# Clipped offsets and their products held in PSUM while they are split into bf16 terms

### What is the reference?

```python
def _L1_conv_ref(x, w_off, b_off, w_def, b_def):
    off = conv2d(x, w_off, b_off, pad=1, dil=1)          # 32 -> 18 channels: (dy, dx) of 9 taps
    off = jnp.clip(off, -1.0, 1.0)
    return deform_conv2d(x, off, w_def, b_def, 1)
...
    w00 = (1 - ly) * (1 - lx)      # ly, lx: fractions of dy, dx
    w01 = (1 - ly) * lx
    w10 = ly * (1 - lx)
    w11 = ly * lx
...
x = x + _L1_conv_ref(_gn(x), ...)
```

### What was edited?

Two PSUM tiles of two banks each, whole[0] (clipped offsets) and whole[1] (swapped offsets, then products), take the place of the SBUF tiles z and rest; the clip and both subtractions write there. ScalarE's relu reads the plain clipped offsets and runs with the first bf16 copy; the products read the swapped offsets from PSUM. The swap writes one pair of banks instead of two in turn and waits for the products of the tile before. In VectorE's step the products move ahead of the first subtraction, and the normalised rows to the end. ScalarE does both tiles' biases at the start of a pair.

```diff
-        z = take(PX0)
-        rest = [take(PX0) for _ in range(2)]
+        whole = [banks(4, 2), banks(6, 2)]
 ...
                     def hi():
                         ac.wait_ge(ready, g * N0 + i + 1 + (1 if s else 0))
                         ac.wait_ge(stk_stored[s][u], STK0 * (g * (N0 // 2) + k + 1))
-                        ac.activation(split[s][0][u], src, ACT.Copy).then_inc(hi_ready[s], 1)
+                        if s == 0:
+                            ac.wait_ge(halves_stored[u], HLV0 * (g * (N0 // 2) + k + 1))
+                            ac.activation(pos[u], whole[0], ACT.Relu)
+                            ac.activation(neg[u], whole[0], ACT.Relu, scale=-1.0)
+                        ac.activation(split[s][0][u], whole[s], ACT.Copy).then_inc(hi_ready[s], 1)
 
                     def mid():
                         ac.wait_ge(rest_ready[s], 1 + g * N0 + i + 1)
-                        ac.activation(split[s][1][u], rest[s], ACT.Copy).then_inc(mid_ready[s], 1)
+                        ac.activation(split[s][1][u], whole[s], ACT.Copy).then_inc(mid_ready[s], 1)
 
                 def offsets(i, u):
                     ac.wait_ge(off_conv, 2 + g * N0 + i + 1)
-                    ac.wait_ge(halves_multiplied, g * N0 + i + 1)
 ...
-                def swapped_halves(i, k, u):
-                    ac.wait_ge(swapped, g * N0 + i + 1)
-                    ac.wait_ge(halves_stored[u], HLV0 * (g * (N0 // 2) + k + 1))
-                    ac.activation(pos[u], banks(4 + 2 * u, 2), ACT.Relu)
-                    ac.activation(neg[u], banks(4 + 2 * u, 2), ACT.Relu, scale=-1.0).then_inc(halves_ready, 1)
                 def offset_step(i, k, u, before):
-                    hi, mid = split_terms(0, ofb[u], i, k, u, off_clipped)
+                    hi, mid = split_terms(0, i, k, u, off_clipped)
                     if u == 0:
                         offsets(i, 0)
+                        offsets(i + 1, 1)
+                    hi()
                     if before is not None:
-                        zhi, zmid = split_terms(1, z, i - 1, before, 1 - u, prods_ready)
-                        swapped_halves(i - 1, before, 1 - u)
-                    hi()
-                    if u == 0:
-                        offsets(i + 1, 1)
-                    if before is not None:
+                        zhi, zmid = split_terms(1, i - 1, before, 1 - u, prods_ready)
                         zhi()
                     mid()
                     if before is not None:
                         zmid()
 ...
                 def swap_offsets(i, u):
                     pe.wait_ge(lo_ready[0], 1 + g * N0 + i + 1)
-                    pe.wait_ge(halves_ready, g * N0 + i + 1)
+                    pe.wait_ge(lo_ready[1], 1 + g * N0 + i)
                     for h in range(2):
                         for t in range(3):
-                            last = nc.tensor.matmul(banks(4 + 2 * u + h), swap[:, :],
+                            last = nc.tensor.matmul(banks(6 + h), swap[:, :],
 ...
                 def clip_offsets(i, u):
                     ve.wait_ge(off_biased, 2 + g * N0 + i + 1)
-                    nc.vector.tensor_scalar(ofb[u], ofb[u], 1.0, -1.0, ALU.min, ALU.max)\
+                    ve.wait_ge(lo_ready[0], 1 + g * N0 + i)
+                    nc.vector.tensor_scalar(whole[0], ofb[u], 1.0, -1.0, ALU.min, ALU.max)\
                       .then_inc(off_clipped, 1)
 
-                def split_rest(s, src, i, u):
-                    n = g * N0 + i
-                    ve.wait_ge(hi_ready[s], n + 1)
-                    ve.wait_ge(lo_ready[s], 1 + n)
-                    nc.vector.tensor_tensor(rest[s], src, split[s][0][u], ALU.subtract)\
+                def split_rest(s, i, u):
+                    ve.wait_ge(hi_ready[s], g * N0 + i + 1)
+                    nc.vector.tensor_tensor(whole[s], whole[s], split[s][0][u], ALU.subtract)\
                       .then_inc(rest_ready[s], 1)
 
                 def split_lo(s, i, u):
                     ve.wait_ge(mid_ready[s], g * N0 + i + 1)
-                    nc.vector.tensor_tensor(split[s][2][u], rest[s], split[s][1][u],
+                    nc.vector.tensor_tensor(split[s][2][u], whole[s], split[s][1][u],
                                             ALU.subtract).then_inc(lo_ready[s], 1)
 
                 def multiply_halves(i, u):
-                    ve.wait_ge(halves_ready, 2 + n + 1)
+                    ve.wait_ge(hi_ready[0], n + 1)
+                    ve.wait_ge(swapped, n + 1)
                     for half, keep in ((pos[u], ALU.max), (neg[u], ALU.min)):
-                        last = stt(out=half, in0=ofb[u], scalar=0.0, in1=half, op0=keep, op1=ALU.mult)
+                        last = stt(out=half, in0=whole[1], scalar=0.0, in1=half, op0=keep, op1=ALU.mult)
 ...
-                    nc.vector.tensor_tensor(z, pos[u], neg[u], ALU.add).then_inc(prods_ready, 1)
+                    nc.vector.tensor_tensor(whole[1], pos[u], neg[u], ALU.add).then_inc(prods_ready, 1)
 
                 def offset_step(i, u, before, ahead):
                     clip_offsets(i, u)
+                    if before:
+                        multiply_halves(i - 1, 1 - u)
+                    split_rest(0, i, u)
+                    if before:
+                        split_rest(1, i - 1, 1 - u)
+                    split_lo(0, i, u)
+                    if before:
+                        split_lo(1, i - 1, 1 - u)
                     if ahead is not None:
                         normalised_rows(*ahead, False)
-                    split_rest(0, ofb[u], i, u)
-                    if before:
-                        multiply_halves(i - 1, 1 - u)
-                    split_lo(0, i, u)
-                    if before:
-                        split_rest(1, z, i - 1, 1 - u)
-                    if before:
-                        split_lo(1, i - 1, 1 - u)
```

More of the change, by code:

```diff
@@ L279, in build @@
         swapped = sem("swapped")
-        halves_ready = sem("halves_ready")
         halves_multiplied = sem("halves_multiplied")
@@ L828, in _ @@
             ac.sem_inc(off_biased, 2)
-            ac.sem_inc(halves_ready, 2)
             ac.sem_inc(c1_ready, 1)
@@ L867, in _, with split_terms @@
                 deviation(LAYERS * g + 1)
-                def split_terms(s, src, i, k, u, ready):
+                def split_terms(s, i, k, u, ready):
                     def hi():
@@ L914, in _ @@
                 offset_step(N0 - 1, N0 // 2 - 1, 1, N0 // 2 - 1)
-                zhi, zmid = split_terms(1, z, N0 - 1, N0 // 2 - 1, 1, prods_ready)
-                swapped_halves(N0 - 1, N0 // 2 - 1, 1)
+                zhi, zmid = split_terms(1, N0 - 1, N0 // 2 - 1, 1, prods_ready)
                 zhi()
@@ L1107, in _ @@
                 swap_offsets(N0 - 1, 1)
-                hold(pe, halves_ready, 2 + N0 * (g + 1))
+                hold(pe, lo_ready[1], 1 + N0 * (g + 1))
                 def spread_coefs(c, t, k, n):
@@ L1470, in _ @@
                 multiply_halves(N0 - 1, 1)
-                split_rest(1, z, N0 - 1, 1)
+                split_rest(1, N0 - 1, 1)
                 split_lo(1, N0 - 1, 1)
```

### What did one profiled run look like?

The page is one execution under the profiler, slowest core; times in us unless marked ns, Lnnn a source line. Parts: engine busy times, 40 slices in busy tenths (PEclk is TensorE's granted clock), DMA queues, the critical chain, the costliest instruction groups (busy, mean ns, idle before and its releaser), DMA issues.

```text
span 4612.6 us, 77194 instructions
## 1 busy us (share of the span) xinstructions
PE 3670.6 (80%) x23969; PEld 1169.8 (25%) x23997; DVE 3400.1 (74%) x3232; ACT 773.7 (17%) x838; POOL 2245.1 (49%) x1158
## 2 busy tenths in 40 slices
PE   2674449999999986997649543799999999599958
PEld 1331112222222213343213221122222222144422
DVE  3677758888888884677338777688888888577653
ACT  1423320000000012111233233000000000211113
POOL 3135428777787762221002543587777777422100
PEclk9886779999999998998779767899999999799978
DMA  2006679999999973000530266899999999510015
GB/s 98 0 19 205 195 226 317 307 319 310 318 314 312 302 247 99 21 21 0 135 136 0 98 200 195 271 319 315 310 315 304 313 313 321 195 26 26 11 36 162
DMA packets 284533, 879.91 MB, mean 191 GB/s; under 512 B 50777, under 2 KB 83617, under 8 KB 283425
## 3 DMA queue, kind: packets, MB, share of 16 engines
q1 hardware_dynamic: 284448, 878.85, 58.3%
HBM read 696.52 MB, written 153.41 MB: 184 GB/s over the span
## 4 chain that ended last, share of the span: by engine, by line
PE 65%; DVE 11%; issue 10%; ACT 4%; DMA 3%; SPq 3%; POOL 2%; DVEq 1%; ACTq 0%; POOLq 0%
PE ps L1148 25%; PE ps L1122 16%; PE ps L1191 12%; PE ps L1059 3%; PE ps L1232 3%; DVE arena L1441 3%; DVE arena L1392 2%; DMA arena<-padded_images 2%; PE ps L1074 2%; PE ps L1235 1%; DVE X L1573 1%; PE ps L1158 1%; SPq L568 1%; DVE arena L1445 1%; POOL X L725 1%
## 5 line engine op out<-in xcount | busy, mean ns | idle before, releaser
L1499 DVE SCALAR_TENSOR_TENSOR arena<-ps,arena 128x1024 f32<-128x1024 f32 x1536 | 1791.4, 1218 | 288.6 <-PE ps L1122 229.7
L761 POOL TENSOR_TENSOR arena<-arena 128x1024 f32<-128x1024 f32 x768 | 1665.3, 2189 | 585.8 <-PE ps L1148 362.7
L1148 PE MATMUL ps<-arena,wq 128*32 128x512 f32 (+1 forms) x10752 | 1319.0, 601 | 0.0
L1122 PE MATMUL ps<-arena,sel 108*128 108x512 bf16 (+1 forms) x3072 | 840.3, 384 | 63.0 <-DMA arena<-product_splits 39.3
L1122 PEld LDWEIGHTS ps<-arena,sel 108*128 108x128 bf16 (+1 forms) x3072 | 205.5, 97 | 965.0 <-DVE arena L1499 574.6
L1191 PE MATMUL ps<-arena,conv1T 128*128 128x512 f32 x768 | 352.4, 621 | 119.8 <-POOL arena L448 98.6
L1148 PEld LDWEIGHTS ps<-arena,wq 128*32 128x32 f32 (+1 forms) x10752 | 272.4, 109 | 674.5 <-issue 620.3
L926 ACT ACTIVATE arena<-ps 128x512 f32<-128x512 f32 x128 | 76.5, 598 | 2075.5 <-PE ps L1148 2075.5
L1191 PE MATMUL ps<-arena,conv2T 128*128 x768 | 353.2, 620 | 29.1 <-DVE arena L1540 29.1
L1074 PE MATMUL ps<-arena,woffT 32*32 32x512 f32 x4608 | 189.8, 706 | 211.5 <-ACT arena L884 177.6
L1059 PE MATMUL ps<-arena 128*128 128x512 f32 x640 | 295.6, 621 | 39.0 <-POOL X L725 31.3
(11 more groups left out here) (162 smaller groups left out, 2763.4 us busy)
## 6 DMA issues: line engine op xcount, KB each, us to landing
arena<-offset_halves SPq DMA_DIRECT2D x768, 512.0 KB, 6.5
arena<-padded_images SPq DMA_DIRECT2D x1024, 164.8 KB, 4.9
padded_images<-arena SPq DMA_DIRECT2D x128, 528.0 KB, 4.4
arena<-padded_images SPq DMA_DIRECT2D x128, 494.2 KB, 5.9
arena<-arena SPq DMA_DIRECT2D x192, 146.1 KB, 3.2
offset_splits<-arena SPq DMA_DIRECT2D x128, 192.0 KB, 3.7
arena<-corners SPq DMA_DIRECT2D x128, 148.5 KB, 2.8
corners<-arena SPq DMA_DIRECT2D x64, 264.0 KB, 2.6
```

The lines of the kernel that those rows point to most:

```text
L761: po.tensor_tensor(A[x % NA], cf[t % NCF], window(1 + kind, b, tap), ALU.mult)\
L1122: last = nc.tensor.matmul(banks(2 * (n % RING) + h), sel[0:k_rows, tap, b % GP, :], st[kind][e][0:k_rows, PX1 * h:PX1 * h + PX1], start=Tr ...
L1148: last = nc.tensor.matmul(rows(banks(6 + b % 2))[C * q:C * q + C], weights, source, start=of_unit < 2, stop=of_unit >= NITEMS // GB - 2)
L1499: stt(out=A[x % NA], in0=rows(banks(2 * (n % RING), 2)), scalar=0.0, in1=window(1 + kind, b, tap), op0=ALU.max, op1=ALU.mult).then_inc(dve ...
```

### What were the times without the change?

| | before |
|---|---|
| time, median of 3 runs | 4604.58 us |
| profiled execution: its own time / its span | 4614.65 us / 4612.6 us |
| PE (matmul) busy | 3670.6 us, 80% |
| DVE (VectorE) busy | 3400.1 us, 74% |
| POOL (GpSimd) busy | 2245.1 us, 49% |
| ACT (ScalarE) busy | 773.7 us, 17% |
| mean granted TensorE clock | 0.897 |

### What was predicted before the run?

No engine was taken as full in the offsets stage; hand-overs, mostly over VectorE, bound it. 15 pairs gaining 4.7 to 7.1 us make 70 to 106 us, taken as 75: 4530 us, range 4490 to 4575.

### What happened to the run time?

Run time went down by 1.5%.

The changed kernel takes 4534.69 us (median of 4 runs, 4530.27 to 4537.44) against 4606.39 us before in the same comparison: ratio 0.9845, 95% interval 0.9828 to 0.9862, or 72 us less. The profiled execution took 4533.6 us with a span of 4531.6 us, at a mean granted clock of 0.904 (0.897 before).

The account below looks back on a forecast made before the run.

Parts of the forecast that it names:

- VectorE's operations on two SBUF operands stretch beside GpSimd, those with a PSUM operand don't: Offsets stage of layer 1: two products take 6.06 us beside GpSimd, against 2 x 1.22 us with one operand from PSUM.
- That placement is the gain; the order only adds a cost: Offsets stage: PSUM operands for products and subtractions, and relu off the chain, bring the gain; normalised rows last are an addition.
- the late rows: Even step: normalised rows come last, 1.5 us to 12.7, though TensorE wants them before the next offset convolution's first part.
- The sum: Walk through a pair from clip over swap, seven VectorE operations, rows, convolution, swap and seven operations to 30.2 us.
- A pair takes 30.2 to 32.6 us instead of 37.3, a gain of 4.7 to 7.1 us: Two 8-row tiles in the offsets stage: 30.2 us, up to 2.4 more if GpSimd stretches the sum of the products.
- 15 full pairs: Offsets stage, sixteen pairs in all: 4.7 to 7.1 us in each of 15 makes 70 to 106 us.
- the 75 us taken: Total gain chosen from 70 to 106 us in the offsets stage, allowing for hand-overs not seen.
- The way to the slower side: Offsets stage: operations with PSUM and bf16 operands or PSUM output stretch anyway; 39 us a pair, near 4635 us; slower 0.09.

### Why the time came out as predicted, and what the reasons missed

The forecast was 4530 us, and the kernel takes 4534.69 us, 72 us less than before. The main cause is that GpSimd's differences hold VectorE up less. With these differences cut to 32 columns the kernel before gains 82 us and the changed one only 39, so 43 us of the gain are relief from them; the other 30 us stay with the cut, as shorter waits. In the offsets stage of the first group VectorE's products, sums and subtractions take 140.8 us instead of 199.6; of these 58.8 us, 15.6 go back into waits and 5.0 into the clip. Two things bring the gain about, and added one after the other they are worth about the same. The first is VectorE's order. With products ahead of the first subtraction, the four subtractions in pairs and the normalised rows last, and nothing else, the kernel before falls by 38 us to 4569.66 us. The second is mostly where operands lie: relu from the plain offsets, a swap into one pair of banks, products that read it from PSUM and ScalarE's new order bring a further 17.5 us together (4552.21 us; no run separates them), and clipped offsets, remainders and z in PSUM the last 17.5 us (4534.69 us). What PSUM brings with the old order wasn't measured, so these shares hold for this sequence only.

VectorE in the offsets stage of the first group, in us. "Operations" are products, sums and subtractions, "waits" the idle time before them, "stage" runs from the first clip to the first coefficient matmul of the next stage:

| kernel | operations | waits | stage | whole kernel |
|---|---|---|---|---|
| before | 199.6 | 71.8 | 300.5 | 4606 |
| before, products first, subtractions in pairs | 204.7 | 43.7 | 277.8 | 4562 |
| the same with the rows last | 155.8 | 98.7 | 283.4 | 4570 |
| changed | 140.8 | 87.4 | 263.3 | 4535 |
| changed, rows right after the clip | 145.9 | 67.7 | 249.0 | 4505 |
| before, GpSimd's differences cut short | 136.2 | 96.7 | 258.4 | 4526 |
| changed, GpSimd's differences cut short | 134.5 | 75.5 | 243.8 | 4496 |

- *VectorE's operations on two SBUF operands stretch beside GpSimd, those with a PSUM operand don't.* Right. Before, the two products took 6.06 us; in the changed kernel all 64 have a mean of 1.220 us. With the normalised rows moved back behind the clip, so that GpSimd works right beside them, they keep 2.35 us for two, and only the sum, with both inputs in SBUF, goes from 1.23 to 3.03 us. With GpSimd's operations cut to 32 columns the kernel before is 82 us faster. The Trainium skill, page "SBUF — State Buffer", section "Who interferes with whom", says that a VectorE instruction with two SBUF inputs contends with a GpSimd instruction that reads SBUF and that one with at most one SBUF input, outside the two-port modes, doesn't; the rows just told agree.
- *That placement is the gain; the order only adds a cost.* This is the step that failed. The prediction spoke of the late rows as something added and gave the order no gain, but the order alone brings 38 us. It works in two ways. The pairs of subtractions hide ScalarE's copies: in the first group the subtractions waited 70.5 us for them before, and 4.6 us with products first and subtractions in pairs. And the late rows let GpSimd work while VectorE waits for the swap, so that less stretches (155.8 against 204.7 us) at the price of longer waits (98.7 against 43.7 us). The sum let seven VectorE operations follow each other without a gap; that part of the order's gain sat in it, but was credited to PSUM.
- *A pair takes 30.2 to 32.6 us instead of 37.3, a gain of 4.7 to 7.1 us.* The mean of six pairs is 32.5 us, a gain of 4.8 us at the low end. (The sum's own terms add up to 29.9 us, not 30.2: 12.7 and 7.0 are 19.7.) In one pair (30.8 us; the six lie between 30.7 and 34.7) the second swap was ready 22.5 us after the first clip, forecast 21.7; the convolution's first part took 6.9 to 8.1 us, forecast 7.0. The even step has a wait that the sum lacked: relu now has to write its two tiles a step earlier than before and waits for the last stores from them ("DMA offset_halves", 93.3 us of ScalarE's idle time in 14 waits between 345 and 600 us), and VectorE's first subtractions wait 18.5 us for ScalarE, 4.2 of them in the first and last tile. What longer buffering of these two tiles would give wasn't tried.
- *15 full pairs.* Twelve steady pairs at 4.8 us make 58 us. The starts, from first to third clip, brought 11.4 us each, and the ends, from the fifteenth clip to the next stage, gave about 3 us each back: 74 us in all. Most of the start's gain isn't stretching: with GpSimd's operations cut to 32 columns it takes 26.6 us in the kernel before and 18.1 in the changed one, and in the kernel before VectorE waits 9.1 us there for a copy that stands on ScalarE behind relu for the swap, a wait that the changed kernel lacks. The forecast had no term for the start. That the total came near the 75 us taken is luck to that degree: too much for the pairs, nothing for the starts.
- *The late rows.* They were named as an addition with no price of their own, and the wait for the swap stood in the walk through the pair. It is real (7.84 us in that pair), and with the rows right behind the clip the changed kernel takes 4505.03 us, 30 us less. With all operands of these operations in SBUF the late rows cost only about 7 us (4569.66 against 4562.18 us, with intervals that overlap a little), since there they take GpSimd's work out of VectorE's way. PSUM makes that shelter superfluous, and its price remains. With the rows right behind the clip the largest wait is for ScalarE: the first subtractions wait 44.7 us for it in the first group.
- *The way to the slower side.* It asked for a stretch of operations with PSUM outputs or bf16 operands. There was none: subtractions into PSUM have a mean of 1.228 us, those from PSUM to bf16 1.221 us. (With its own 39 us a pair the sum would give about 4630, not 4635 us.)

GpSimd still costs the changed kernel 39 us. In the first group the cut to 32 columns takes 7.1 us of stretch from the sums (1.675 us each against 1.233, 16 of them) and 10.6 us from the first subtractions' wait for ScalarE (18.5 to 7.9): 17.7 us, or 35 us in two groups. With the cut, ScalarE's wait for the stores of the products (offset_halves) falls from 93.3 to 51.1 us, and SyncE, which issues all stores in one order, waits 0.7 instead of 22.5 us for GpSimd's last difference between 345 and 600 us. That fits these stores being held up behind GpSimd's tiles; no run separated it, and it stays open.

### What carries over to other kernels?

When operations stretch beside another engine there are two cures: give them an operand from PSUM, or place them so that the other engine works during a wait. They overlap, so each must be measured with and without the other, and an order made for the second can be a cost once the first is in: here moving the rows back took another 30 us off. And when a sum walks through a new order without gaps, ask how much of the result that order would give alone.

### What did the runs show of the hardware?

The stretch is mutual. Beside a busy VectorE with SBUF operands GpSimd's operation on 1056 columns took 2.92 us, beside an idle one 1.95 us, and VectorE's 1.22 us became up to 3.7 us; six differences took 18.3 us in the run with all VectorE operands in SBUF and early rows, and 14.7 us with late rows. A clip from SBUF to SBUF takes 0.69 us alone and up to 2.65 us beside GpSimd, from SBUF to PSUM 1.22 us always (1.216 to 1.229 over 32). The Trainium skill, page "VectorE: DVE Perf Modes", section "Why PSUM operands drop a tier", says that an fp32 operation with any PSUM operand runs at the plain rate; the 0.69 and 1.22 us agree. So the clip pays 0.53 us for its steadiness, little against the 4.8 us of a pair.
